# Moving the first feed-forward rows, the weights' split and the last pieces within the seam of a two-part graph-attention kernel

## The chip, the cores and the metric

One Trainium2 chip, one core. The metric is device microseconds of one launch. A core has five engines that run their own instruction streams and meet at semaphores: TensorE (PE: matmuls and transposes into PSUM), VectorE (DVE), ScalarE (ACT), GpSimd (POOL) and SyncE (SP, which issues all DMAs of this kernel). Each engine takes its instructions in order; a wait on a semaphore holds everything behind it on that engine.

## The reference, cut to what matters

Thirty-two graphs of 256 nodes with 512 features, 8 heads of 64. All arithmetic is float32.

```python
h = jnp.maximum(_layernorm(x), 0.0)                         # "pe" below
edge = _attn(lin(h, n2e_q), lin(h, n2e_k), lin(h, n2e_v), adj.transpose)
edge = _ln(edge + h, norm1_g, norm1_b)
node = _attn(lin(h, e2n_q), lin(edge, e2n_k), lin(edge, e2n_v), adj)
node = _ln(h + node, norm2_g, norm2_b)
f = gelu(lin(node, ffn_w1, ffn_b1))                         # 512 -> 2048
out = _ln(node + lin(f, ffn_w2, ffn_b2), norm3_g, norm3_b)  # 2048 -> 512
return x + out
```

## The kernel before

**Products.** To keep float32 accuracy each operand is split into a high part in the fp32r format (a rounding copy) and a low part (the difference), and each product is three matmuls: high by high, high by low, low by high (`three`, lines 750 to 752; `hidden`, lines 1412 to 1414; `outcome`, lines 1429 to 1431). A split is always a copy on ACT, DVE or POOL and then a subtraction on DVE or POOL.

**Part 1, attention** (`attention_part`). For each of 32 batches there are two attentions: att 1 (nodes to edges) and att 2 (edges to nodes). One attention of one batch is a `Half`; halves of the two attentions alternate. A half works in two quads of four heads. In each quad PE makes scores (`scores`, L819), DVE adds the mask and finds the maxima (`maxima`, L1067), ACT takes exponentials (`exps`, L945), PE transposes the probabilities (L827), ACT and DVE split them (`probs_hi` L953, `probs_lo` L1073), and PE weighs the values (`weigh_values`, L844 and L845). While DVE and ACT work on the maxima and exponentials, PE fills the time with the projections of a later half, its "side": eight groups j in two pieces c. Groups 0 and 1 turn the input rows (L771), 2 to 5 are queries and keys, 6 and 7 values. Which piece goes where in a half is written out by hand in `SIDE_PIECES`, `END_PIECES` and `LAST_PIECES`: one tuple per quad, of three places: before the transposes of the probabilities, before the weighing, and in the middle of the weighing. The matching `..._SPLITS` say where ACT and DVE split the groups.

The end of the part is its own pattern: the last edges half (att 1, batch 31), the half before the last (att 2, batch 30, `end`), then `project(end.side)`, which does the groups of `BETWEEN` outside any half, then the last half (att 2, batch 31). Rows of a finished half go DVE (`head_rows` L295), POOL (`residual` L306), DVE (`row_moments` L313), POOL (`row_power` L323, `normalise` L330), and SP stores them (`store_node` L337) and waits until they have landed.

**Part 2, feed-forward** (`feed_forward_part`). 16 passes of 512 rows. A pass makes 16 steps f: `hidden(f)` 12 matmuls of 512 columns, gelu on ACT (L1480), split on DVE (L1530, L1532), `outcome(f-1)` 12 matmuls of 512 columns into four accumulators. Its input rows come back from memory in 32 by 32 blocks (`load_blocks` L1303), are turned by DVE (L1494), scaled by ACT (L1459), and split by DVE (L1500, L1502). For pass 0 the blocks are loaded in attention (`load_z_blocks`, L647), but the turning, scaling and splitting stands at the start of part 2. Between the two parts all engines meet once (L346).

**Weights of part 2** (`FeedWeights`). 16 halves, eight of w1 and eight of w2, each 512 KB, split into high and low parts which lie in the region "matrices" over the weights and tiles of attention that are no longer used. A half is loaded by SP into a stage, copied by ACT (`feed_hi`, L987 in part 1, L1464 in part 2) and subtracted by DVE (`feed_lo`, L1156 and L1507). There are two stages, so the load of half m waits for the split of half m-2. Halves 0 to 7 (all of w1) are split in attention, 8 to 15 in pass 0, one after each gelu; PE waits for them in `outcome` at even f.

Of the kernel before, what the change touches and what calls it, by code (L numbers as in the profile page):

```python
# [12 lines left out]
P = 128  # L13
# [15 lines left out]
BLOCK = 32  # L29

# [40 lines left out]
class FeedWeights:  # L71
# [10 lines left out]
    FIRST = PARTS  # L82
    AT_QUADS_EDGES = {0: (0,), 1: (1,)}
    AT_QUADS_BEFORE = {0: (2,), 1: (3, 4)}
    AT_GROUPS = {1: 5, 4: 6, 5: 7}

    def __init__(self, nc, ctx, w1, w2):
        self.region = ctx.enter_context(nc.sbuf_tensor("matrices", [P, 2 * self.PARTS * self.SIZE], F32R))
        self.w1_dram, self.w2_dram = w1, w2
        self.staged = [ctx.enter_context(nc.semaphore(f"feed_staged{i}")) for i in range(2)]  # L90
# [116 lines left out]
class Rows:  # L207
# [3 lines left out]
    def __init__(self, nc, ctx):  # L211
# [5 lines left out]


# [13 lines left out]
        self.adj_raw = nc.alloc_sbuf_tensor_at("adj_raw", [P, NT, N], F32, offset=place + 4 * (DC + 2) * N)  # L232
        self.heads_part, self.heads_t = sb("heads_part", [P, N]), [sb(f"heads_t{i}", [P, N]) for i in range(2)]
# [5 lines left out]
        self.gain2_c, self.bias2_c, self.b1_c = sb("gain2_c", [P, DC]), sb("bias2_c", [P, DC]), sb("b1_c", [P, FT])  # L239

# [15 lines left out]
        self.s_z_blocks = sem("z_blocks_loaded")  # L256
        self.s_passed = {"sp": sem("rows_passed_sp"), "dve": sem("rows_passed_dve")}
# [74 lines left out]

    def store_node(self, sp, half, node_rows):
# [9 lines left out]
def attention_part(nc, x, adj, adj_t, w, columns, bv1_row, bv2_row, peeled_rows, node_rows, ff_columns, feed, late):  # L343


    with ExitStack() as ctx:  # L346
# [27 lines left out]
        q_hi = {a: sb(f"q{a}_hi", [P, PAIRS, N], F32R) for a in (1, 2)}  # L374
        q_lo = {a: sb(f"q{a}_lo", [P, PAIRS, N], F32R) for a in (1, 2)}
        k_hi = {a: sb(f"k{a}_hi", [P, PAIRS, N], F32R) for a in (1, 2)}
        k_lo = {a: sb(f"k{a}_lo", [P, PAIRS, N], F32R) for a in (1, 2)}
# [8 lines left out]
        pe = [sb(f"pe{i}", [P, NT, D]) for i in range(2)]  # L386
# [106 lines left out]
        def _(sp):  # L493
# [39 lines left out]
            def load_feed(*halves):  # L533

                for m in halves:
                    if m >= 2:
                        sp.wait_ge(feed.hi_ready, m - 1)
                        hold(sp, s_passed["sp"])
                        sp.wait_ge(feed.lo_ready, m - 1)
                        hold(sp, s_passed["sp"])  # L540
# [34 lines left out]
            def half(h):  # L575
                if h.att == 2:
# [5 lines left out]
                    if h.is_last:  # L582
                        load_z_blocks()
# [1060 lines left out]
```

## Time and profile before

| | us |
|---|---|
| median of 3 runs | 3404.39 |
| lowest and highest run | 3401.18, 3404.52 |
| the profiled execution | 3396.5 |
| its span, from the first to the last instruction | 3394.7 |

| engine | busy us | share of the span |
|---|---|---|
| PE | 3314.7 | 98% |
| DVE | 2270.0 | 67% |
| ACT | 1504.1 | 44% |
| POOL | 1478.5 | 44% |

Attention ends on PE at 1933 us of the span and feed-forward follows. A row of the timeline gives start, duration, engine, line, operation, tiles and shapes, and in brackets how long the engine stood idle before it and what ended that. A row of a table of stretches gives the stretch, its length, each engine's busy time with its count of instructions, the granted TensorE clock as a share of 2.4 GHz, the DMA share and GB/s. A row of a table of groups gives count, busy time and mean duration. The wait for a semaphore is put down to the last one that came.

### The profile page before, as it was taken

What the parts mean: (1) busy time and instruction counts of PE and PEld (TensorE: products, weight loads), DVE (VectorE), ACT (ScalarE), POOL (GpSimd) and SP (SyncE); (2) the same over time, 40 slices, a digit from 0 to 9 for tenths busy, and PEclk for the clock granted to TensorE, in tenths of its full rate; (3) what the DMA queues carried; (4) which work ended last, traced back from release to release, by engine and by line L of the source; (5) the groups of instructions that cost most, each with busy time, mean ns of one, the idle gap of its engine ahead of it and who ended that gap; (6) DMA issues with size and microseconds to landing.
All of it is one profiled execution on the core that took longest, in us unless ns stands there. A gap on an engine that the chain in (4) does not pass through costs nothing. (4 is left out here: it accounts for less than half of the span.)

```text
span 3394.7 us, 61446 instructions
## 1 busy us (share of the span) xinstructions
PE 3314.7 (98%) x21584; PEld 2928.1 (86%) x21584; DVE 2270.0 (67%) x5757; ACT 1504.1 (44%) x4136; POOL 1478.5 (44%) x1125
## 2 busy tenths in 40 slices
PE   6899999999999999999999799999999999999997
PEld 5899999999999999999999678888888888888886
DVE  5688888888888888888888744444444444444443
ACT  4566666666666666666666521111111111111110
POOL 1265555555555555555655233333333332222224
PEclk8999999999999999999999899999999999999999
DMA  3122323232222223232232421111111111111110
GB/s 115 44 73 75 77 73 76 70 78 73 73 73 75 74 73 79 69 82 70 73 79 74 122 73 50 50 50 50 49 49 49 49 49 32 39 40 45 41 50 25
DMA packets 521789, 217.49 MB, mean 64 GB/s; under 512 B 385472, under 2 KB 465344, under 8 KB 521536
## 3 DMA queue, kind: packets, MB, share of 16 engines
q1 hardware_dynamic: 521536, 214.24, 23.9%
q8 instruction: 144, 2.36, 0.3%
q14 instruction: 109, 0.89, 0.1%
HBM read 148.14 MB, written 66.06 MB: 63 GB/s over the span
## 5 line engine op out<-in xcount | busy, mean ns | idle before, releaser
L750 PE MATMUL proj_ps<-matrices 128*128 128x256 f32 (+1 forms) x2560 | 805.4, 315 | 7.2 <-DVE matrices L1041 7.1
L752 PE MATMUL proj_ps<-matrices 128*128 128x256 f32 (+1 forms) x2560 | 781.4, 305 | 0.0
L751 PE MATMUL proj_ps<-matrices 128*128 128x256 f32 (+1 forms) x2560 | 781.2, 305 | 0.0
L1480 ACT ACTIVATE hid<-hid_ps,b_c 128x512 f32<-128x512 f32 x256 | 175.9, 687 | 1186.2 <-PE hid_ps L1414 1186.2
L1530 DVE CAST hid_hi<-hid 128x512 fp32r<-128x512 f32 x256 | 151.7, 593 | 763.1 <-ACT hid L1480 763.1
L750 PEld LDWEIGHTS proj_ps<-matrices 128*128 128x128 f32 x2560 | 489.9, 191 | 40.7 <-issue 8.6
L752 PEld LDWEIGHTS proj_ps<-matrices 128*128 128x128 f32 x2560 | 489.7, 191 | 21.7
L751 PEld LDWEIGHTS proj_ps<-matrices 128*128 128x128 f32 x2560 | 490.6, 192 | 15.9
L945 ACT ACTIVATE probs<-quad_ps,neg_max 128x256 f32<-128x256 f32 x1024 | 468.7, 484 | 78.0 <-DVE neg_max L1067 69.1
L1429 PE MATMUL out_ps<-matrices,hid_hi 128*128 128x512 f32 x1024 | 405.6, 396 | 6.5 <-DVE hid_lo L1532 6.5
L1067 DVE CUSTOM_DVE_ANT_0 quad_ps<-quad_ps,mask 128x256 f32<-128x256 f32 x1024 | 402.1, 459 | 13.0 <-POOL mask L665 8.7
L1412 PE MATMUL hid_ps<-z_t_hi,matrices 128*128 128x512 f32 x1024 | 406.2, 397 | 4.5 <-DVE z_t_lo L1502 4.5
L1414 PE MATMUL hid_ps<-z_t_hi,matrices 128*128 128x512 f32 x1024 | 404.3, 395 | 0.0
L1431 PE MATMUL out_ps<-matrices,hid_lo 128*128 128x512 f32 x1024 | 404.3, 395 | 0.0
L1413 PE MATMUL hid_ps<-z_t_lo,matrices 128*128 128x512 f32 x1024 | 403.3, 394 | 0.0
L1430 PE MATMUL out_ps<-matrices,hid_hi 128*128 128x512 f32 x1024 | 403.2, 394 | 0.0
L1373 POOL TENSOR_TENSOR rstd<-var,neg_half 128x4 f32<-128x4 f32 x16 | 16.3, 1018 | 827.2 <-DVE var L1546 827.2
L1073 DVE TENSOR_TENSOR probs_t_lo<-quad_ps,probs_t_hi 128x512 fp32r<-128x512 f32 x512 | 338.2, 682 | 4.3 <-ACT probs_t_hi L953 4.3
L267 ACT ACTIVATE heads_part<-heads_ps 64x256 f32<-64x256 f32 x512 | 193.8, 379 | 282.2 <-DVE heads_t L277 183.7
L953 ACT ACTIVATE probs_t_hi<-quad_ps 128x512 fp32r<-128x512 f32 x512 | 269.0, 652 | 2.2
L330 POOL TENSOR_SCALAR rows<-rows,row_mv,row_rstd 128x512 f32<-128x512 f32 x128 | 266.9, 2093 | 6.7
L827 PE MATMUL quad_ps<-ident,probs 128*128 128x128 f32 x2048 | 251.4, 276 | 13.0 <-ACT probs L945 12.9
(112 smaller groups left out, 6700.6 us busy)
## 6 DMA issues: line engine op xcount, KB each, us to landing
pe<-x SPq DMA_DIRECT2D x32, 512.0 KB, 3.5
pe_rows<-pe SPq DMA_DIRECT2D x32, 512.0 KB, 2.8
pe_again<-pe_rows SPq DMA_DIRECT2D x32, 512.0 KB, 3.9
node_rows<-rows SPq DMA_DIRECT2D x64, 256.0 KB, 2.6
z_blocks<-node_rows SPq DMA_DIRECT2D x64, 256.0 KB, 4.3
z<-node_rows SPq DMA_DIRECT2D x16, 1024.0 KB, 6.8
xr<-x SPq DMA_DIRECT2D x16, 1024.0 KB, 8.1
out<-xr SPq DMA_DIRECT2D x64, 256.0 KB, 2.0
```

The lines of the kernel that those rows point to most:

```text
L750: mm(out, stat_hi, mov_hi, start=first, stop=False)
L751: mm(out, stat_hi, mov_lo, start=False, stop=False)
L752: return mm(out, stat_lo, mov_hi, start=False, stop=last)
L945: last = act.activation(probs[:, u % QUAD, t, :], quad_ps[u % QUAD][:, t * N:(t + 1) * N], ACT.Exp, bias=neg_max[:, u % QUAD, t:t + 1], sc ...
L1067: last = dve.tensor_tensor_reduce(s, s, mask[h.slot][:, t, :], -SCALE, 3e38, ALU.add, ALU.min, neg_max[:, u % QUAD, t:t + 1])
L1073: dve.tensor_tensor(probs_t_lo[:, u % QUAD, :, :].rearrange("p t n -> p (t n)"), quad_ps[u % QUAD][:, :], probs_t_hi[:, u % QUAD, :, :].re ...
L1412: mm(o, feed.w1(0, d, f), z_t_hi[:, d, :], start=d == 0, stop=False)
L1413: mm(o, feed.w1(0, d, f), z_t_lo[:, d, :], start=False, stop=False)
L1414: last = mm(o, feed.w1(1, d, f), z_t_hi[:, d, :], start=False, stop=d == DC - 1)
L1429: mm(o, hid_hi[f % 2][:, s], feed.w2(0, f), start=f == 0, stop=False)
L1430: mm(o, hid_hi[f % 2][:, s], feed.w2(1, f), start=False, stop=False)
L1431: last = mm(o, hid_lo[f % 2][:, s], feed.w2(0, f), start=False, stop=f == FT - 1)
```

## The change

Five things are changed together.

- **First rows.** Turning (`z_turn`), scaling (`z_raw`) and splitting (`z_split`) of the input of pass 0 move from the start of part 2 into part 1: DVE turns them in `project` between the halves, after a k split each, ACT scales them in the last half after its first quad, POOL splits them in the last half between residual and row power. Their tiles lie over `pe` and over the q and k tiles of the slot that the last half doesn't use. The blocks are loaded one half earlier.
- **Weights.** The halves are split in the order of `ORDER`: first the four first halves of w1 (for steps 0 to 7), then w2 halves and second halves of w1 as they are first used. Four are split in part 1 (`FIRST = 4`), twelve in pass 0, one after each gelu. PE waits for the second halves of w1 at step 8. In pass 0 SP issues three loads of halves before the blocks of pass 1.
- **Last edges.** Groups 0 and 1 of the last half's side move from between the halves into the second quad of the half before.
- **Last values.** Piece (6, 0) moves from the last half to between the halves, and (6, 1), (7, 0), (7, 1) all stand in the last half's first place.
- **Offset.** A tile "between" fills the space so that tiles of attention and of feed-forward begin at the weights' offset within 2 KB.

```diff
@@ pieces by hand @@
-END_PIECES = [([(2, 0), (2, 1), (3, 0)], [(3, 1)], []), ([], [], [])]
-END_SPLITS = [([2], [3], []), ([], [], [])]
-LAST_PIECES = [([(6, 0), (6, 1), (7, 0)], [(7, 1)], []), ([], [], [])]
-LAST_SPLITS = [([6], [7], []), ([], [], [])]
-
-BETWEEN = [0, 1, 4, 5]
+END_PIECES = [([(2, 0), (2, 1), (3, 0)], [(3, 1)], []), ([], [(0, 0), (0, 1), (1, 0), (1, 1)], [])]
+END_SPLITS = [([2], [3], []), ([], [0, 1], [])]
+LAST_PIECES = [([(6, 1), (7, 0), (7, 1)], [], []), ([], [], [])]
+LAST_SPLITS = [([6, 7], [], []), ([], [], [])]
+
+BETWEEN_PIECES, BETWEEN_SPLITS = [(4, 0), (4, 1), (5, 0), (5, 1), (6, 0)], [4, 5]
@@ FeedWeights @@
-    FIRST = PARTS
-    AT_QUADS_EDGES = {0: (0,), 1: (1,)}
-    AT_QUADS_BEFORE = {0: (2,), 1: (3, 4)}
-    AT_GROUPS = {1: 5, 4: 6, 5: 7}
+    ORDER = [0, 2, 4, 6, 8, 9, 10, 1, 3, 11, 5, 7, 12, 13, 14, 15]
+    FIRST = 4
+    AT_QUADS_EDGES = {0: (0,), 1: (1, 2)}
+    AT_QUADS_END = {1: (3,)}
...
+    def place(self, i):
+        if i < self.FIRST:
+            return (1, 1) if i == 1 else (0, max(i, 1))
+        return 2 + i % 2, (i - self.FIRST) // 2 + 1
+    def count(self, m):
+        return self.ORDER.index(m) + 1
@@ Rows: tiles @@
+        self.z_t = sb("z_t", [P, DC, ROWS])
+        self.pe = [nc.alloc_sbuf_tensor_at(f"pe{i}", [P, NT, D], F32, offset=place + i * 4 * NT * D) for i in range(2)]
+        self.z_t_hi, self.z_t_lo = sb("z_t_hi", [P, DC, ROWS], F32R), sb("z_t_lo", [P, DC, ROWS], F32R)
+        self.qk = [nc.alloc_sbuf_tensor_at(n, [P, PAIRS, N], F32R, offset=place + i * 4 * PAIRS * N)
+                   for i, n in enumerate(("q2_hi", "q2_lo", "k2_hi", "k2_lo"))]
...
+        sb("between", [P, (nc.sbuf_base - start) % ROW_STEP and (ROW_STEP - (nc.sbuf_base - start) % ROW_STEP) // 4])
@@ Rows: steps @@
+    def z_turn(self, dve, r, c):
+        if c == 0:
+            dve.wait_ge(self.s_z_blocks, (r + 1) * 16 * (P // BLOCK))
+        dve.transpose(self.z_t[:, c, :], self.z_blocks[:, c, :]).then_inc(self.s_z_turned, 1)
+    def z_raw(self, act, r, c):
+        act.wait_ge(self.s_z_turned, r * DC + c + 1)
+        act.activation(self.z_t[:, c, :], self.z_t[:, c, :], ACT.Identity, bias=self.bias2_c[:, c:c + 1],
+                       scale=self.gain2_c[:, c:c + 1]).then_inc(self.s_z_raw, 1)
+    def z_split(self, engine, r, c):
+        engine.wait_ge(self.s_z_raw, r * DC + c + 1)
+        engine.tensor_copy(self.z_t_hi[:, c, :], self.z_t[:, c, :]).then_inc(self.s_z_hi, 1)
+        engine.wait_ge(self.s_z_hi, r * DC + c + 1)
+        engine.tensor_tensor(self.z_t_lo[:, c, :], self.z_t[:, c, :], self.z_t_hi[:, c, :].bitcast(F32), ALU.subtract)\
+            .then_inc(self.s_z_lo, 1)
@@ part 1, SP @@
-                    if m >= 2:
-                        sp.wait_ge(feed.hi_ready, m - 1)
...
+                    if i >= 2:
+                        sp.wait_ge(feed.lo_ready, max(i - 1, 1) + (i == 3))
...
-                else:
-                    load_feed(5, 6, 7)
...
-                    if h.is_last:
-                        load_z_blocks()
                     if h.is_before_last:
-                        load_feed(2)
+                        load_feed(3)
...
                     if h.is_before_last:
-                        load_feed(3, 4)
+                        load_z_blocks()
...
-                        load_feed(1)
+                        load_feed(1, 2)
@@ part 1, POOL, half @@
                     late.residual(pool, h.before, pe_again if h.before.att == 2 else pe[h.before.par])
+                    if h.is_last:
+                        for c in range(DC):
+                            late.z_split(pool, 0, c)
                     late.row_power(pool, h.before)
@@ part 1, ACT, half @@
+                    if h.is_last and q == 0:
+                        for c in range(DC):
+                            late.z_raw(act, 0, c)
@@ part 1, DVE, project @@
+                for j in BETWEEN_SPLITS if side.late else range(GROUPS):
                     project_lo(side, j)
...
+                    if side.late:
+                        dve.wait_ge(feed.lo_ready, feed.FIRST)
+                        for c in (0, 1) if j == BETWEEN_SPLITS[0] else (2, 3):
+                            late.z_turn(dve, 0, c)
@@ part 2, SP, pass 0 @@
+                    if isinstance(r, int) and r == 0:
+                        for i in range(feed.FIRST + 2, feed.FIRST + 5):
+                            load_feed(i)
                     sp.wait_ge(f_turned, (r + 1) * DC)
                     load_blocks(r + 1)
                     if isinstance(r, int) and r == 0:
-                        for m in range(feed.FIRST + 2, feed.HALVES):
-                            load_feed(m)
+                        for i in range(feed.FIRST + 5, feed.HALVES):
+                            load_feed(i)
@@ part 2, PE @@
+                    if isinstance(r, int) and r == 0 and f == FT // 2:
+                        pe_eng.wait_ge(feed.hi_ready, feed.count(2 * d + 1))
+                        pe_eng.wait_ge(feed.lo_ready, feed.count(2 * d + 1))
...
-                    pe_eng.wait_ge(feed.hi_ready, feed.FIRST + f // 2 + 1)
-                    pe_eng.wait_ge(feed.lo_ready, feed.FIRST + f // 2 + 1)
+                    pe_eng.wait_ge(feed.hi_ready, feed.count(2 * DC + f // 2))
+                    pe_eng.wait_ge(feed.lo_ready, feed.count(2 * DC + f // 2))
@@ part 2, ACT @@
             def setup():
-                for c in range(DC):
-                    rows_raw(0, c)
                 late.heads_across(act, last_rows, PAIRS - 1)
-                feed_hi(feed.FIRST)
-                feed_hi(feed.FIRST + 1)
...
-                    if isinstance(r, int) and r == 0 and feed.FIRST + 2 + f < feed.HALVES:
-                        feed_hi(feed.FIRST + 2 + f)
+                    if isinstance(r, int) and r == 0 and feed.FIRST + f < feed.HALVES:
+                        feed_hi(feed.FIRST + f)
@@ part 2, DVE @@
             def setup():
-                rows_turn(0, 0)
-                for c in range(DC):
-                    if c + 1 < DC:
-                        rows_turn(0, c + 1)
-                    rows_split(0, c)
                 late.heads_sum(dve, last_rows, PAIRS - 1)
-                feed_lo(feed.FIRST)
...
-                        if feed.FIRST + 1 + f < feed.HALVES:
-                            feed_lo(feed.FIRST + 1 + f)
+                        if feed.FIRST + f < feed.HALVES:
+                            feed_lo(feed.FIRST + f)
```

## Rows read from the trace of the kernel before

**Rows 1.** The page, first part: busy time, share of the span, instructions.
```profile
PE 3314.7 (98%) x21584; PEld 2928.1 (86%) x21584; DVE 2270.0 (67%) x5757; ACT 1504.1 (44%) x4136; POOL 1478.5 (44%) x1125
```
**Rows 2.** Timeline of PE, 1874 to 2000: start, us, what [idle before].
```profile
1887.81 3.85 PE L827 MATMUL quad_ps<-ident,probs 128*128 128x128 f32 x16 [4.83 <-ACT probs L945]
...
1899.44 0.36 PE L750 MATMUL proj_ps<-matrices 128*128 128x256 f32 x1 [2.94 <-DVE matrices L1041]
...
1908.80 0.39 PE L819 MATMUL quad_ps<-k_hi,q_hi 64*128 64x256 f32 x2 [1.89 <-issue]
...
1920.14 0.36 PE L844 MATMUL heads_ps<-probs_t_hi,v 128*128 128x256 f32 x1 [1.75 <-issue]
...
1925.55 0.65 PE L827 MATMUL quad_ps<-ident,probs 128*128 128x128 f32 x4 [1.65 <-ACT probs L945]
...
1937.07 0.47 PE L1412 MATMUL hid_ps<-z_t_hi,matrices 128*128 128x512 f32 x1 [3.73 <-DVE z_t_lo L1502]
...
1959.29 0.77 PE L1429 MATMUL out_ps<-matrices,hid_hi 128*128 128x512 f32 x1 [6.49 <-DVE hid_lo L1532]
```
**Rows 3.** Stretches: length, busy PE, PEld, DVE, ACT, POOL, granted clock, DMA.
```profile
1899.44:1908.80 9.36, 7.47 (x50) 7.30 (x50) 4.65 (x7) 4.21 (x7) 0.00 (x0) 0.82 0.47 144
...
1933.33:1946.63 13.30, 8.81 (x25) 6.20 (x25) 10.95 (x20) 7.88 (x10) 0.10 (x1) 0.74 0.85 310
1946.63:1964.55 17.92, 11.43 (x42) 8.91 (x40) 7.02 (x9) 3.84 (x5) 4.25 (x3) 0.73 0.71 166
1964.55:2036.90 72.35, 72.35 (x312) 58.71 (x311) 32.67 (x42) 15.32 (x21) 24.47 (x15) 1.00 0.18 59
```
**Rows 4.** Timeline of DVE: the split of a weights half.
```profile
1884.57 1.23 DVE L1156 TENSOR_TENSOR matrices<-pe,matrices 128x1024 fp32r<-128x1024 f32 x1
```
**Rows 5.** Timeline of POOL: a split in pairs, residual, power, normalisation.
```profile
1783.34 0.61 POOL L707 CAST matrices<-turned 128x512 fp32r<-128x512 f32 x1 [5.08 <-DVE turned L1104]
...
1785.27 0.61 POOL L707 CAST matrices<-blocks 128x512 fp32r<-128x512 f32 x1
...
1918.33 2.51 POOL L306 TENSOR_TENSOR rows<-rows,pe_again 128x512 f32<-128x512 f32 x2 [26.05 <-DVE rows L295]
1922.77 0.72 POOL L323 TENSOR_TENSOR row_rstd<-row_var,neg_half 128x2 f32<-128x2 f32 x1 [1.93 <-DVE row_var L319]
1923.59 4.13 POOL L330 TENSOR_SCALAR rows<-rows,row_mv,row_rstd 128x512 f32<-128x512 f32 x2
```
**Rows 6.** Timeline of SP's queue at the seam; issues from 1800 to 2000.
```profile
1927.83 1.27 SPq L337 DMA_DIRECT2D node_rows<-rows  x2
1934.12 0.91 SPq L1314 DMA_DIRECT2D xr<-ffn_w  x2
...
node_rows<-rows SPq DMA_DIRECT2D x8, 256.0 KB, 2.6
```
**Rows 7.** ACT's wait for a weights half; SP's queue; issues of weights halves.
```profile
1956.33 1.06 ACT L1464 ACTIVATE matrices<-xr 128x1024 fp32r<-128x1024 f32 x1 [11.46 <-DMA xr<-ffn_w]
...
1939.29 12.22 SPq L1303 DMA_DIRECT2D z_blocks<-node_rows  x4
...
xr<-ffn_w SPq DMA_DIRECT2D x8, 512.0 KB, 3.7
```
**Rows 8.** Timeline of DVE in pass 0: the hidden rows' low part, twice.
```profile
1974.59 0.69 DVE L1532 TENSOR_TENSOR hid_lo<-hid,hid_hi 128x512 fp32r<-128x512 f32 x1
...
1986.56 1.66 DVE L1532 TENSOR_TENSOR hid_lo<-hid,hid_hi 128x512 fp32r<-128x512 f32 x1
```
**Rows 9.** Groups of PE by shape, 1400 to 1900 and 2040 to 3370.
```profile
L752 PE MATMUL proj_ps<-matrices 128*128 128x512 f32 x134 | 52.4, 391 | 0.0
...
L845 PE MATMUL heads_ps<-probs_t_lo,matrices 128*128 128x256 f32 x144 | 35.9, 283 | 0.0
...
L845 PE MATMUL heads_ps<-probs_t_lo,v 128*128 128x256 f32 x136 | 33.6, 282 | 0.0
...
L1412 PE MATMUL hid_ps<-z_t_hi,matrices 128*128 128x512 f32 x959 | 378.8, 395 | 0.0
```

More of the change, by code:

```diff
@@ L385, in attention_part @@
                   2: place(NT, H * P).rearrange("p t (h n) -> p t h n", h=H)}
-        pe = [sb(f"pe{i}", [P, NT, D]) for i in range(2)]
+        pe = late.pe
         pe_again, blocks, turned, adj_raw = late.pe_again, late.blocks, late.turned, late.adj_raw
@@ L884, in project @@
             def project(side):
-                for j in BETWEEN if side.late else range(GROUPS):
-                    side_piece(side, j, 0)
-                    side_piece(side, j, 1)
+                for j, c in BETWEEN_PIECES if side.late else [(j, c) for j in range(GROUPS) for c in range(2)]:
+                    side_piece(side, j, c)
             def side_pieces(h, q, place):
@@ L983, in setup, with feed_hi @@
                 act.wait_ge(s_biases, 2)
-            def feed_hi(m):
-                act.wait_ge(feed.staged[m % 2], 16 * (m // 2 + 1))
-                act.activation(feed.half(m, 0), feed_stage[m % 2], ACT.Copy).then_inc(feed.hi_ready, 1)
+            def feed_hi(i):
+                at, loads = feed.place(i)
+                act.wait_ge(feed.staged[at], 16 * loads)
+                act.activation(feed.half(feed.ORDER[i], 0), feed_stage[at], ACT.Copy).then_inc(feed.hi_ready, 1)
             def project(side):
-                for j in BETWEEN if side.late else range(GROUPS):
+                for j in BETWEEN_SPLITS if side.late else range(GROUPS):
                     project_hi(side, j)
@@ L1152, in setup, with feed_lo @@
                 dve.tensor_copy(bias_parts[:, 0:1], neg_half[:, 0:1]).then_inc(s_biases, 1)
-            def feed_lo(m):
-                dve.wait_ge(feed.hi_ready, m + 1)
-                dve.tensor_tensor(feed.half(m, 1), feed_stage[m % 2], feed.half(m, 0).bitcast(F32), ALU.subtract).then_inc(feed.lo_ready, 1)
+            def feed_lo(i):
+                m, at = feed.ORDER[i], feed.place(i)[0]
+                dve.wait_ge(feed.hi_ready, i + 1)
+                dve.tensor_tensor(feed.half(m, 1), feed_stage[at], feed.half(m, 0).bitcast(F32), ALU.subtract)\
+                    .then_inc(feed.lo_ready, 1)
             def project(side):
-                for j in BETWEEN if side.late else range(GROUPS):
+                for j in BETWEEN_SPLITS if side.late else range(GROUPS):
                     project_lo(side, j)
-                    if side.batch == B - 1 and j in feed.AT_GROUPS:
-                        feed_lo(feed.AT_GROUPS[j])
+                    if side.late:
+                        dve.wait_ge(feed.lo_ready, feed.FIRST)
+                        for c in (0, 1) if j == BETWEEN_SPLITS[0] else (2, 3):
+                            late.z_turn(dve, 0, c)
                     if side.batch == 0 and j == 1:
```

106 lines of the change are left out of this document (49 added, 57 removed).

## Prediction

> **What bounds the kernel now.** I read the page's first part, then the table of stretches, then the timeline of TensorE (PE) around the seam between attention and feed-forward, and last what the other engines did there. The page says that PE is busy 98% of the span [rows 1]; from there only two things can move the time: the few places where PE stands still, and its pace. The change touches the last two attention halves and feed-forward pass 0, so I read only the stretches around 1850 to 2040 us. There PE is idle in seven places of over 1 us [rows 2]: 4.83, 2.94, 1.89, 1.75, 1.65, 3.73 and 6.49, together 23.3 us. After the long ones the granted clock falls: the stretches of rows 3 show 0.82, 0.74 and 0.73, against 1.00 afterwards, which is the 2.4 GHz level; the others mix it with the level of 1.2. At 1.00 a matmul of 512 columns takes 0.232 us (72.35 us for 312 [rows 3]), at the low level nearly twice that, so idle time is paid for a second time behind the gap. The reader should see that the last two gaps, before the first hidden product and before the second outcome, lie in feed-forward, and that every gap is ended by DVE, ACT or a semaphore hand-over, never by PE's own work. All times below are places in the trace of before.
>
> **Weights split in another order.** Feed half 2 is now split a quarter earlier (end of the last edges half), half 3 at the end of the next half, and the three splits between the halves go. One split costs DVE 1.23 us [rows 4] and stood right before the maxima that end the 4.83 us gap. It moves 15 us up the same chain of maxima, exponentials and splits, which has little slack there: about 1.1 us later at 1871 and 1.2 us earlier at 1885. I count 0; were the slack larger, it would give back up to 1.2 us, were there none, it would cost as much.
>
> **Last edges turned earlier.** The eight 128x128 transposes (1.03 us in all, 1895.46 to 1896.49) go from between the halves to before the last values are weighed; their splits on ACT and DVE run beside that weighing. In before PE waited 2.94 us for the second split. Now: transposes of probabilities and heads end at about 1892.4, the turning takes 1.7 (clock still low), the weighing 2.0, so the first k projection starts at 1896.2 instead of 1899.44. POOL's rows for it are ready at 1889.8, before PE arrives. The stretch 1899.44 to 1908.80 ran at 0.82 because of that gap [rows 3]: its 48 matmuls of 256 columns took 7.5 us, and at half of 0.232 and a little they take 5.8. First values piece (6,0) then covers 1.4 us of the wait for the k split, 1.89 us before, about 0.5 after. Scores of the last half start at 1904.0, not 1908.80: **4.8 us** earlier. DVE's four new transposes of z between the k splits end at 1905.1, when the first maxima could start at 1904.9: 0.2, and PE has three pieces to do before it wants them. They wait on loads that are issued some 25 us earlier, by SP after the residual of the half before.
>
> **Values placed anew.** All three remaining pieces stand ahead of the transposes, so the 1.75 us wait for the last values split [rows 2] goes; the splits stand now ahead of DVE's four probability splits, which makes PE wait about 1.0 in pieces. But the second quad hangs on another chain: head rows, POOL's residual, DVE's moments, heads sum, maxima, exponentials. It started at 1918.33 with the residual [rows 5] and starts 4.9 us earlier, no more. So PE's attention ends at 1928.4 instead of 1933.33, **4.9 us** earlier, with a wider gap in place of the 1.65. ACT's four affine steps (z_raw) fall into the time in which ACT waits for that heads sum: 1914.5 to 1917.4, and ACT is wanted at 1918.6. Cost 0; up to 2.9 if the slack is not there.
>
> **The new wait: POOL and SP at the seam.** POOL splits z now. The nearest rows are its split of a same-sized tile: a pair every 1.93 us (1783.34 to 1785.27 [rows 5]), so four pairs take 7.7 us, between the residual (ends 1915.9) and the normalisation. Queued behind are the power (0.8 with its hand-over), the normalisation (4.13 [rows 5]), the bias, and on SP the store of the node rows, which SP waits for to land: 1915.9 + 7.7 + 0.8 + 4.1 = 1928.5, the second store is issued at 1929.3 and lands 2.6 us later [rows 6], 1931.9; POOL itself ends at 1931.1. All engines start feed-forward together (SP at 1934.12 [rows 6], 0.3 after the last one ended), so feed-forward starts at about 1932.3: only **1.8 us** earlier, PE standing idle for 4 us before it. Bounds: 1929.0 if POOL and the store were hidden (3.3 better), 1935.5 if POOL took as long for a pair as for a normalisation of one tile and a half (3 worse). I take the value of the same-sized rows.
>
> **No turning of z in feed-forward.** In before the two first hidden products and their wait lasted from 1934.12 to 1946.63, 12.5 us. After: 0.3 to the first matmul, 24 x 0.232 = 5.6, and the low clock after a 4 us gap, 2.9 (as after the 6.49 us gap, where it stayed low from 1959.29 to 1965.1): 8.8, **3.7 us** less.
>
> **The wait for a weights half on ACT.** ACT stood 11.46 us for a load [rows 7] that SP issued only after four z loads which took 12.22 us to issue, and the second gelu stood behind it: the 6.49 us gap, with low clock behind. In after no load stands ahead of gelu 1 but halves 4 and 5, issued first thing, and each later half is split after its gelu, one per 5.57 us. From 1946.63 to the third hidden product (1964.55) before took 17.9 us; ideal is 0.4 + 36 x 0.232 = 8.8: **9.1 us** less. Check of each half against a landing of 3.7 [rows 7], 1.06 on ACT and 1.22 on DVE: half 4 is split at 1941.1 and wanted at 1941.7; half 6 may land 2 us late behind the 4 MB of start loads, which delays ACT but not PE; halves 7 to 10 have 4 us to spare.
>
> **The half with no slack.** Half 11 is wanted by the fourth group of hidden product 8. In that time POOL runs its twelve z and x steps, and DVE's split of hidden takes 1.66 us instead of 0.69 [rows 8]; it comes out at 1981.3 where PE wants it at 1980.1: a new gap of **1.2 us** (bounds 0 and 2.5). The Trainium skill ("SBUF — State Buffer", section "SBUF: two separate sides") says that DVE instructions with two SBUF inputs and GpSimd share one port pair as an exclusive lock. The rows agree: only instructions of that kind or copies within SBUF grew. By the rule the z splits moved to POOL could suffer too, but DVE's work beside them reads PSUM, and by it the sum would stay.
>
> **Tiles at another offset.** Everything placed after the weights moves within its 2 KB. Values read from the weights' region and from outside it take the same, 283 and 282 ns [rows 9], so 0. Both ends: the values projection, both operands within the region, takes 391 ns against 395 in feed-forward; 4 ns on 6144 feed-forward matmuls is 25 us, either way.
>
> **Sum.** 1.8 + 3.7 + 9.1 - 1.2 = 13.4 us (the 4.8 and 4.9 lie inside the first term, eaten by POOL and SP). The profiled execution took 3396.5 us, a span of 3394.7 and 1.8 around it; it would take 3383.1. It lies 7.9 below the median of the runs, 3404.4, so I subtract from that: **3391.0 us**.
>
> **Rivals.** (a) The halves come late after all: twelve instead of eight are loaded in pass 0, ACT takes them in order, and one late landing like that of rows 7 brings back a gap of 6.5 with 2.9 of low clock: 13.4 - 9.4 = 4.0, 3400.4. For it: the start loads are the same and the halves come one by one, each waiting for the one two before; against it: the z loads, which held SP, now come after three halves. (b) Slower: the offset. If a moving and a stationary operand at the same place in their 2 KB step get in each other's way, every matmul of feed-forward pays; from 13.4 / 6144 = 2.2 ns each the gain is gone, and at the 4 ns of rows 9 the kernel takes 3415.6. Against it: the two equal forms of rows 9, and that the values projection, with both operands at the weights' offset, is not the slower one. (c) The same in the other direction, 3366. (d) POOL as the bound: a pair takes 3 us, or DVE's maxima hold it up; feed-forward starts at 1936.0, 3.7 later, and the gain falls to 9.7: 3394.7. (e) It doesn't do what it says: the turning waits for POOL's rows in PE's order and pushes the weighing; then the gap moves up, but POOL and the store set the seam anyway and at most 1.5 is lost.
>
> **How the numbers follow.** Forecast with its bounds (gain 8 to 20: all seam bounds, the clock's 2.9 and the 0 to 2.5 of half 11) and (d), (e): 0.76. (a): 0.13. (b): 0.06. (c): 0.05. About 0.2%, 6.8 us, is what a measurement of this kernel can tell from no change. Faster than 3397.6: most of the forecast and (c), 0.74; within: (a) and the weak end of the forecast, 0.19; slower: (b) and unknown, 0.07. The range goes from a gain of 21 to one of 3: 3383 to 3401.
>
> **What would show it.** Right: PE's first k projection follows the weighing with no gap over 0.5; a gap of about 4 us at the seam, ended by the common start, with SP's store or POOL's bias the last to end; first hidden product with no wait on z; no wait on ACT for a weights load over 3 us before the fourth gelu; a gap near 1 us before hidden product 8; 512-column matmuls of feed-forward at 395 ns as in rows 9. Wrong: ACT waiting over 5 us for a load, another mean of the feed-forward matmuls, or feed-forward starting later against PE's end than 6 us.

## The result, and the profile after

The changed kernel takes 3349.95 us (median of 4 runs, 3349.4 to 3350.73), the kernel before 3404.1 beside it (3401.18 to 3404.52): a ratio of 0.9843, 95% interval 0.9826 to 0.986. It is faster, by 54 us instead of the forecast 13, and outside the range of 3383 to 3401. The profiled execution took 3349.4 us, a span of 3347.6, which is 47.1 less than the span of before; the other 7 us of the 54 are the place of before's profiled execution below its median, which the prediction named. They are scatter of before: in a later set its runs reach from 3395.68 to 3404.4 with a median of 3398.39, beside 3350.38 for the changed kernel, 48 us apart.

Four stretches, read from the starts of matmuls in both timelines of PE, hold the whole difference of the spans. A group of 12 matmuls is a product; the order is hidden 0, hidden 1, outcome 0, hidden 2, outcome 1, hidden 3, and so on.

| stretch | before | after | gain | forecast |
|---|---|---|---|---|
| to the common start of feed-forward | 1934.12 | 1932.35 | 1.8 | 1.8 |
| from there to outcome 0 | 12.87 | 8.06 | 4.8 | 3.7 |
| from there to hidden 3 | 17.56 | 8.26 | 9.3 | 9.1 |
| from there to PE's last matmul | 1411.93 | 1380.66 | 31.3 | -1.2 |

The first three are the seam: 15.9 against 14.6 foretold. The fourth holds the surprise: two thirds of the gain lie in the 1400 us of feed-forward behind pass 0's first steps, where the change, apart from the weights' splits in pass 0, does little but move tiles.

PE's row of the page, against [rows 1]: the same 21584 instructions, 38 us less busy time.

```profile
PE 3276.9 (98%) x21584; PEld 2919.7 (87%) x21584; DVE 2269.5 (68%) x5749; ACT 1503.6 (45%) x4136; POOL 1493.1 (45%) x1133
```

The table of stretches, PE alone, in the middle of feed-forward; first before, then after. Columns: stretch, length, PE's busy time with its count, granted clock, DMA share, GB/s.

```profile
2000.00:2400.00 400.00, 400.00 (x1726) 1.00 0.16 44
2400.00:2800.00 400.00, 400.00 (x1726) 1.00 0.19 52
```
```profile
2000.00:2400.00 400.00, 400.00 (x1766) 1.00 0.18 50
2400.00:2800.00 400.00, 400.00 (x1766) 1.00 0.19 52
```

In both PE never stops and the granted clock is 1.00, yet 1766 matmuls pass instead of 1726: 226.5 ns each instead of 231.8 by these counts, 226.7 instead of 232.0 from start to start. Over 6144 matmuls 5.3 ns are 32 us. The groups of PE by shape say the same of single matmuls, 2040 to 3330 us, after (count, busy time, mean ns of one); before has 393 to 395 in all six, as L1412 in [rows 9].

```profile
L1464 PE MATMUL hid_ps<-z_t_hi,matrices 128*128 128x512 f32 x944 | 367.2, 389 | 0.0
L1465 PE MATMUL hid_ps<-z_t_lo,matrices 128*128 128x512 f32 x944 | 367.2, 389 | 0.0
...
L1481 PE MATMUL out_ps<-matrices,hid_hi 128*128 128x512 f32 x952 | 370.4, 389 | 0.0
```

The seam after, PE's timeline, to be read against [rows 2]: of the seven gaps of over 1 us three are left.

```profile
1888.07 0.66 PE L873 MATMUL quad_ps<-ident,probs 128*128 128x128 f32 x4 [3.65 <-ACT probs L990]
...
1903.61 0.39 PE L865 MATMUL quad_ps<-k_hi,q_hi 64*128 64x256 f32 x2 [0.51 <-issue]
...
1920.45 3.85 PE L873 MATMUL quad_ps<-ident,probs 128*128 128x128 f32 x16 [3.70 <-ACT probs L990]
...
1932.65 0.47 PE L1464 MATMUL hid_ps<-z_t_hi,matrices 128*128 128x512 f32 x1 [4.41 <-PEq L394]
...
1978.70 0.47 PE L1464 MATMUL hid_ps<-z_t_hi,matrices 128*128 128x512 f32 x1 [0.63 <-DVE matrices L1542]
...
1985.31 0.47 PE L1481 MATMUL out_ps<-matrices,hid_hi 128*128 128x512 f32 x1 [0.24 <-DVE matrices L1542]
```

And what sets the 4.41: POOL's timeline and SP's queue, against [rows 5] and [rows 6]. The four pairs of z splits stand between residual and power, POOL ends with the bias at 1930.66, and everything starts at 1932.35, behind SP's store.

```profile
1913.15 2.52 POOL L337 TENSOR_TENSOR rows<-rows,pe_again 128x512 f32<-128x512 f32 x2 [20.43 <-DVE rows L326]
1915.62 0.61 POOL L376 CAST z_t_hi<-z_t 128x512 fp32r<-128x512 f32 x1
...
1917.53 0.61 POOL L376 CAST z_t_hi<-z_t 128x512 fp32r<-128x512 f32 x1
...
1923.25 0.72 POOL L354 TENSOR_TENSOR row_rstd<-row_var,neg_half 128x2 f32<-128x2 f32 x1
1924.07 4.14 POOL L361 TENSOR_SCALAR rows<-rows,row_mv,row_rstd 128x512 f32<-128x512 f32 x2
1928.18 2.48 POOL L736 TENSOR_TENSOR pe_again<-pe_again,bv_row 128x512 f32<-128x512 f32 x2
...
1928.31 1.27 SPq L385 DMA_DIRECT2D node_rows<-rows  x2
1932.35 0.90 SPq L1360 DMA_DIRECT2D xr<-ffn_w  x2
```

### The profile page after: what moved, and what is told of

It reads as the page before. It is cut to its first block and busy times, and to the rows that moved or that the text cites. A ratio compares the mean times of both kernels' runs of the same rounds, so it can differ in the third digit from the quotient of the medians.

```text
span 3347.6 us, 61433 instructions
## 1 busy us (share of the span) xinstructions
PE 3276.9 (98%) x21584; PEld 2919.7 (87%) x21584; DVE 2269.5 (68%) x5749; ACT 1503.6 (45%) x4136; POOL 1493.1 (45%) x1133
## 5 line engine op out<-in xcount | busy, mean ns | idle before, releaser
L1464 PE MATMUL hid_ps<-z_t_hi,matrices 128*128 128x512 f32 x1024 | 399.1, 390 | 5.0 <-PEq L394 4.4
L1466 PE MATMUL hid_ps<-z_t_hi,matrices 128*128 128x512 f32 x1024 | 399.1, 390 | 0.0
L1481 PE MATMUL out_ps<-matrices,hid_hi 128*128 128x512 f32 x1024 | 398.5, 389 | 0.3 <-DVE matrices L1542 0.2
L1482 PE MATMUL out_ps<-matrices,hid_hi 128*128 128x512 f32 x1024 | 398.4, 389 | 0.0
L873 PE MATMUL quad_ps<-ident,probs 128*128 128x128 f32 x2048 | 251.2, 276 | 14.6 <-ACT probs L990 14.4
```

The costliest lines, as they stand in the source:

```text
L1464: mm(o, feed.w1(0, d, f), z_t_hi[:, d, :], start=d == 0, stop=False)
L1466: last = mm(o, feed.w1(1, d, f), z_t_hi[:, d, :], start=False, stop=d == DC - 1)
L1481: mm(o, hid_hi[f % 2][:, s], feed.w2(0, f), start=f == 0, stop=False)
L1482: mm(o, hid_hi[f % 2][:, s], feed.w2(1, f), start=False, stop=False)
```

## The experiments on the place of the tiles

Two theories stood against each other. P: the pace of a feed-forward matmul depends on where its two operands lie within their 2 KB, which the filler tile changed. Q: the pace comes with the new streams and waits (fewer collisions on semaphores, another order of loads). By the addresses of the built kernels, the weights' region begins at 1152 within 2 KB in both; in before all feed-forward tiles begin at 1024, 128 bytes less, in after at 1152, the same place.

**e1_no_between.** After without the filler: the z tiles stay at 1152, the hidden tiles fall back to 1024.

```diff
-        sb("between", [P, (nc.sbuf_base - start) % ROW_STEP and (ROW_STEP - (nc.sbuf_base - start) % ROW_STEP) // 4])
```

> The changed kernel without its filling tile: q, k, v of one slot, probabilities and the hidden tiles begin again 128 bytes before the weights' offset (1024 against 1152 within 2 KB), while the first rows' tiles z_t stay at the weights' offset, since they lie before the filling tile. Theory P (place: a 512-column matmul is slower when its two operands differ in their place within 2 KB): the hidden products (w1 by z_t) stay at the 390 ns of the changed kernel, the outcome products (hidden by w2) go back to 394 to 396 ns; 3072 matmuls by 5.2 ns, 16 us: about 3366. Theory Q (the new stream of pass 0 and its waits changed the pace): both stay at 390, 3350.

Measured: 3378.32 us (3377.59 to 3381.84), ratio 0.9936 [0.9919, 0.9952], with before at 3402.51. One tile of 128 bytes, which nothing reads or writes, is worth 28 us. Its groups by shape, same window:

```profile
L1480 PE MATMUL out_ps<-matrices,hid_hi 128*128 128x512 f32 x929 | 367.9, 396 | 0.0
...
L1463 PE MATMUL hid_ps<-z_t_hi,matrices 128*128 128x512 f32 x931 | 366.3, 393 | 0.0
...
L1464 PE MATMUL hid_ps<-z_t_lo,matrices 128*128 128x512 f32 x932 | 362.2, 389 | 0.0
```

Q falls. The outcome, whose hidden operand is displaced, is as slow as in before. The hidden product is slow in part although its own operands lie right: from one start to the next its first seven matmuls take 224 to 236 ns, the next four 227. So a slow product also costs the one behind it something, which made the loss larger than the 16 us that P had expected from one product in two. Hidden 1 of a pass bears this out: it follows hidden 0 and no outcome, and its matmuls take 226 to 227 ns from the first on.

**e2_before_ff_128.** Before, with 128 bytes ahead of the feed-forward tiles, nothing else.

```diff
+        sb("shift", [P, 32])
         z = [sb("z0", [P, RT, D]), late.z1]
```

> The kernel before with one unused tile of 128 bytes ahead of the feed-forward tiles, so that these alone begin at the weights' offset; attention and the seam are untouched. Theory P: both feed-forward products go from 395 to 389 or 390 ns, 6144 matmuls by 5.2 ns, 32 us: about 3372. Theory Q: no change, 3404 and 395 ns. If attention has a part of the gain, the result is short of 32 us under P.

Measured: 3364.86 us (3362.64 to 3366.86), ratio 0.9895 [0.9878, 0.9911]. All six lines fall to 389 ns; the stretch from hidden 3 to the end takes 1379.46 us. This one part, alone, gives two thirds of the gain of the whole change. Groups of PE by shape:

```profile
L1415 PE MATMUL hid_ps<-z_t_hi,matrices 128*128 128x512 f32 x950 | 369.6, 389 | 0.0
...
L1431 PE MATMUL out_ps<-matrices,hid_hi 128*128 128x512 f32 x948 | 368.8, 389 | 0.0
```

**e3_z640_hid384 and e4_z64_hid256.** Before, with the z tiles and the hidden tiles each put at another place by unused tiles ahead of them (numbers for e3; e4 has 16 and 48 words).

```diff
+        sb("shift_z", [P, 160])
         z_t = sb("z_t", [P, DC, ROWS])
...
+        sb("shift_hid", [P, 448])
         hid = [sb(f"hid{i}", [P, ROWS]) for i in range(2)]
```

> The kernel before with z_t moved by 640 bytes (512 beyond the weights' offset) and the hidden tiles by 384 (256 beyond it). Under P with a step of 2 KB both products stay at about 395 ns; with a step of 512 bytes the hidden products are at 390 and the outcome products at 395; with a step of 256 both are at 390. Under Q both stay at 395.

> The kernel before with z_t moved by 64 bytes (64 before the weights' offset) and the hidden tiles by 256 (128 beyond it). Under P with steps of 128 bytes or more the outcome products stay at about 395 unless the sign matters, and the hidden products lie between 390 and 395 if the loss grows with the distance, or at 395 if any difference costs the same. Under Q both stay at 395.

Measured, one execution each: e3 3371.22 us, e4 3401.25 us, beside a median of 3402.51 for before. Neither product lies at the weights' place in e3, and both are fast. Groups of PE by shape, first e3:

```profile
L1417 PE MATMUL hid_ps<-z_t_hi,matrices 128*128 128x512 f32 x948 | 369.3, 390 | 0.0
...
L1432 PE MATMUL out_ps<-matrices,hid_hi 128*128 128x512 f32 x944 | 367.3, 389 | 0.0
```

e4, by 64 bytes less and by 128 more than the weights:

```profile
L1417 PE MATMUL hid_ps<-z_t_hi,matrices 128*128 128x512 f32 x927 | 365.7, 394 | 0.0
...
L1432 PE MATMUL out_ps<-matrices,hid_hi 128*128 128x512 f32 x922 | 364.4, 395 | 0.0
```

**e5_all_128.** Is it the tile's own place, or the difference to the weights? Before, with 128 bytes ahead of the weights' region: everything moves, differences stay.

```diff
+        ctx.enter_context(nc.sbuf_tensor("shift", [P, 32], F32))
         self.region = ctx.enter_context(nc.sbuf_tensor("matrices", [P, 2 * self.PARTS * self.SIZE], F32R))
```

> Kernel before, with a 128-byte tile ahead of the weights' region: the weights and every tile behind them move by 128 bytes together, so the feed-forward tiles lie at 1152 within their 2 KB as in the changed kernel, but still 128 bytes less than the weights (now 1280). Theory P (what counts is the difference between the places of the two operands): feed-forward matmuls stay at 393 to 395 ns and the time at that of before, about 3402 us. Rival R (what counts is the tiles' own place): 389 to 390 ns, about 3367 us.

Measured: 3399.68 us (8 runs), ratio 0.9994 [0.9983, 1.0004], all six lines at 393 to 396 ns. Groups of PE by shape:

```profile
L1413 PE MATMUL hid_ps<-z_t_hi,matrices 128*128 128x512 f32 x925 | 365.9, 396 | 2.1 <-issue 2.1
...
L1430 PE MATMUL out_ps<-matrices,hid_hi 128*128 128x512 f32 x921 | 363.7, 395 | 0.0
```

The tiles lie where they are fast in after, and are slow: their own place doesn't decide it, and the difference to the weights accounts for it. One rival is left: e5 moved the weights too, to 1280, and no run has weights and tiles together at a place other than 1152. That an equal place is fast everywhere is argued, not shown.

**e6_z512_hid160.** Which differences? As e3, with 128 and 424 words.

> Kernel before, with the z tiles 384 bytes and the hidden tiles 32 bytes beyond the weights' place in the 2 KB (so far: 512, 256 and 0 fast, -128, -64 and +128 slow). Theory P256 (only differences that are multiples of 256 bytes are fast): both products slow, 393 to 395 ns, about 3402 us. Rival D (slow only near a difference of 128, fast from 256 on and at nearly 0): both fast, 389 to 390 ns, about 3368 us. If one of the two products is fast and the other slow, about 3385 us, and the one tells which difference is enough.

Measured: 3398.76 us in one execution; both products are slow. Groups of PE by shape:

```profile
L1417 PE MATMUL hid_ps<-z_t_hi,matrices 128*128 128x512 f32 x928 | 365.4, 394 | 0.0
...
L1432 PE MATMUL out_ps<-matrices,hid_hi 128*128 128x512 f32 x924 | 364.6, 395 | 0.0
```

All kernels in one table. The difference is the place of the tile less that of the weights' region, in bytes within 2 KB; mean ns of hidden (high by high) and outcome (high by high) from the groups by shape; the last column, hidden 3 to PE's last matmul, leaves out attention, whose end lies up to 4.2 us apart between executions of equal attention code (1932.25 in e2, 1936.49 in e3). In e3 and e5 it holds one stop of PE, of 2.27 and 2.05 us, with 3.4 us at the lower clock level behind it.

| kernel | z | hidden rows | ns hidden | ns outcome | us |
|---|---|---|---|---|---|
| before | -128 | -128 | 395 | 395 | 1411.9 |
| e5 | -128 | -128 | 396 | 395 | 1417.1 |
| e4 | -64 | 128 | 394 | 395 | 1414.9 |
| e6 | 384 | 32 | 395 | 395 | 1413.3 |
| e1 | 0 | -128 | 393 | 396 | 1408.3 |
| e3 | 512 | 256 | 390 | 389 | 1383.3 |
| e2 | 0 | 0 | 389 | 389 | 1379.5 |
| after | 0 | 0 | 389 | 389 | 1380.7 |

Differences of 0, 256 and 512 are fast, but for e1's hidden product with its slow neighbour; -128, -64, 32, 128 and 384 are slow. In e4 and e6 both products are slow on their own account: all 12 of their matmuls stay above 227 ns, where e1's hidden product comes back to 227 after seven. The stationary operand (the 128x128 one, 512 bytes wide) steps by 512 through its tile, so its place within 512 bytes is the same in every matmul. That fits with what the steps show: each of the 12 matmuls of a product keeps its own time within 1.2 ns over steps 2 to 13. What in the chip makes it so, no run shows. The Trainium skill ("SBUF — State Buffer", section "SBUF: two separate sides") says that PE, unlike DVE and GpSimd with their shared pair, never waits on anyone at its ports. The runs don't contradict that for other engines, since the slow pace is the same in every pass. But a matmul takes 5 ns more or less here by the places of PE's own two operands, and that measurement decides.

## The experiments on the seam

The second question was whether the 15.9 us of the seam came by the steps foretold. The same code near attention's end starts up to 3.4 us apart between executions (1888.07 in after, 1891.44 in e10), so places are told from the start of the transposes in the quad before (behind the gap of 3.6 to 3.7 us, 1888.07 in after). From there after takes 44.28 us to the common start, and 44.01 in e11_after_again, the same kernel once more beside e7, e9 and e8. The runs of e7 and e9 overlap with those of e11, so what these two show rests on the places in the traces, not on the medians.

> The changed kernel itself, as the measure for the runs beside it. All theories: 3349 to 3351 us, feed-forward starts at 1932.3 to 1932.4.

Measured: 3350.38 us (3349.66 to 3352.2).

**e7_edges_between.** After, with the last edges turned between the halves again.

```diff
-END_PIECES = [([(2, 0), (2, 1), (3, 0)], [(3, 1)], []), ([], [(0, 0), (0, 1), (1, 0), (1, 1)], [])]
-END_SPLITS = [([2], [3], []), ([], [0, 1], [])]
-BETWEEN_PIECES, BETWEEN_SPLITS = [(4, 0), (4, 1), (5, 0), (5, 1), (6, 0)], [4, 5]
+END_PIECES = [([(2, 0), (2, 1), (3, 0)], [(3, 1)], []), ([], [], [])]
+END_SPLITS = [([2], [3], []), ([], [], [])]
+BETWEEN_PIECES, BETWEEN_SPLITS = [(0, 0), (0, 1), (1, 0), (1, 1), (4, 0), (4, 1), (5, 0), (5, 1), (6, 0)], [0, 1, 4, 5]
...
-                    if side.late:
+                    if side.late and j >= 4:
                         dve.wait_ge(feed.lo_ready, feed.FIRST)
-                        for c in (0, 1) if j == BETWEEN_SPLITS[0] else (2, 3):
+                        for c in (0, 1) if j == 4 else (2, 3):
```

> Changed kernel, but the last edges are turned and split between the two halves again, as before; nothing else. Theory (the second quad, POOL's rows and the store all hang on the scores of the last half, so they move with them): PE waits 2 to 3 us for the splits with a low clock behind, the residual on POOL and the common start of feed-forward come 4 to 5 us later, 3354 to 3355 us. Rival (the time is eaten by the wait at the seam): start of feed-forward within 1 us of 1932.35, 3350 to 3351 us.

Measured: 3352.85 us (3351.11 to 3353.85), 2.5 more than e11. PE's gap is back, residual and start come 3 us later, counted from the same transposes (28.08 against 25.08 for the residual, 47.28 against 44.28 for the start). Timelines of PE and POOL:

```profile
1888.55 3.85 PE L873 MATMUL quad_ps<-ident,probs 128*128 128x128 f32 x16 [3.65 <-ACT probs L990]
...
1899.21 0.35 PE L796 MATMUL proj_ps<-matrices 128*128 128x256 f32 x1 [1.98 <-DVE matrices L1088]
...
1916.63 2.53 POOL L337 TENSOR_TENSOR rows<-rows,pe_again 128x512 f32<-128x512 f32 x2 [23.42 <-DVE rows L326]
...
1935.83 0.10 POOL L1403 MEMSET neg_half<- 128x4 f32 x1 [1.69 <-POOLq L394]
```

The rival falls: nothing of it is eaten at the seam. The size was 3 and not 4 to 5. Of the 5.5 us by which the last half's transposes come earlier in after (21.39 us behind those before, against 26.85), 3.0 are the edges. The other 2.5 belong to what e7 keeps. They are not the values: e9, which puts these back, has the transposes at 21.07, as e11 at 21.10. That leaves mainly the three splits of weights halves less between the halves. In e7's trace what is left shows as a gap of 1.98 instead of 2.94 and as a granted clock of 1.00 instead of 0.82 in the k projections behind it; no run undoes them alone.

**e9_values_before.** After, with the last values placed as before.

```diff
-LAST_PIECES = [([(6, 1), (7, 0), (7, 1)], [], []), ([], [], [])]
-LAST_SPLITS = [([6, 7], [], []), ([], [], [])]
-BETWEEN_PIECES, BETWEEN_SPLITS = [(4, 0), (4, 1), (5, 0), (5, 1), (6, 0)], [4, 5]
+LAST_PIECES = [([(6, 0), (6, 1), (7, 0)], [(7, 1)], []), ([], [], [])]
+LAST_SPLITS = [([6], [7], []), ([], [], [])]
+BETWEEN_PIECES, BETWEEN_SPLITS = [(4, 0), (4, 1), (5, 0), (5, 1)], [4, 5]
```

> Changed kernel, but the last pieces of values are placed as before: one more is done inside the last half, one between the halves less, and the last split stands behind the transposes again; nothing else. Theory (the last quad hangs on the residual of the half before, not on these pieces): PE's gaps before the last half's scores and before its weighing grow by 1 to 2 us together, while the residual on POOL and the start of feed-forward move by less than 0.7 us: 3349.5 to 3351 us. Rival (the placement is a gain of its own): start 1.5 us later or more, 3351.5 us or more.

Measured: 3352.38 us (3351.35 to 3353.91), 2.0 more than e11. The theory fell: the start comes 46.20 us behind the transposes, 1.9 to 2.2 later, as the rival had it, by a path that neither side had named. The residual doesn't come later (24.74 us behind the transposes, 25.08 in after). But PE weighs late, behind the values split (1.74), and so the head rows and ACT's copies of them come late; ACT's z steps stand behind those, and POOL's first z split, behind its residual, waits for them. Timelines of PE, ACT and POOL:

```profile
1904.47 0.39 PE L865 MATMUL quad_ps<-k_hi,q_hi 64*128 64x256 f32 x2 [1.88 <-ACT k_hi L979]
1915.78 0.36 PE L890 MATMUL heads_ps<-probs_t_hi,v 128*128 128x256 f32 x1 [1.74 <-issue]
...
1917.01 0.77 ACT L298 ACTIVATE heads_part<-heads_ps 64x256 f32<-64x256 f32 x2 [2.33 <-PE heads_ps L891]
1917.80 2.93 ACT L371 ACTIVATE z_t<-z_t,bias_c,gain_c 128x512 f32<-128x512 f32 x4
...
1918.69 0.61 POOL L376 CAST z_t_hi<-z_t 128x512 fp32r<-128x512 f32 x1 [2.22 <-ACT z_t L371]
```

So the new placement of the values is worth 2 us because the z steps behind it are on the way to the store.

**e10_weights_last.** After, with the first two weights halves of pass 0 loaded behind the start loads instead of ahead of them.

```diff
-                load_feed(feed.FIRST)
-                load_feed(feed.FIRST + 1)
                 load(z[0], node_rows, 0, f_z[0])
                 load(xr[0], x, 0, f_x[0])
                 for dst, src in zip((gain2, bias2, gain3, bias3, b2_row), row_vectors):
                     sp.dma_start(dst[:, :], src.to_broadcast([P, D])).then_inc(f_vec, 16)
+                load_feed(feed.FIRST)
+                load_feed(feed.FIRST + 1)
```

> Changed kernel, but at the start of feed-forward the two weights halves are loaded after the z rows, the x rows and the five vectors instead of ahead of them; nothing else. Theory (the order of loads at the seam is what gave back the 9 us of waiting on ACT and PE): the half is issued some 5 us later and lands behind the start loads, ACT waits for it with the next gelu behind it, PE stands still 4 to 7 us before the first or second outcome and runs at the low clock behind that: 3350 + 6 to 10 = 3356 to 3360 us. Rival (the start loads don't gate the halves; the gain comes from the turning alone): within 1 us of 3350.

Measured: 3361.19 us (3360.62 to 3362.44), 11 us more than after. Timelines of PE, of ACT and of SP's queue:

```profile
1952.19 0.77 PE L1481 MATMUL out_ps<-matrices,hid_hi 128*128 128x512 f32 x1 [8.84 <-DVE matrices L1542]
...
1949.73 1.06 ACT L1511 ACTIVATE matrices<-xr 128x1024 fp32r<-128x1024 f32 x1 [8.82 <-DMA xr<-ffn_w]
...
1939.39 23.84 SPq L1360 DMA_DIRECT2D xr<-ffn_w  x5
```

The theory holds, with a wait of 8.8 instead of 4 to 7. The half was issued 4 us after the common start (1935.38) instead of with it, behind the start loads, and ACT waited for it until 1949.73, 10.3 us after the issue, where the median landing in before is 3.7 [rows 7]. By these, some 6.6 us of the delay are the slower landing and 4.0 the later issue. (The 23.84 us in the queue's row hold five loads and the waits between them.) In this change the order of loads on one queue decides 8.8 us of waiting and 11 us of time.

**e8_pool_order.** A version that should beat both: POOL splits one z tile in the time in which it would wait for DVE's moments, the power and the normalisation follow at once, and two tiles come behind; DVE splits the fourth while it waits for ACT's probability copies.

```diff
                     if h.is_last:
-                        for c in range(DC):
-                            late.z_split(pool, 0, c)
+                        late.z_split(pool, 0, 0)
                     late.row_power(pool, h.before)
                     late.normalise(pool, h.before)
+                    if h.is_last:
+                        late.z_split(pool, 0, 1)
+                        late.z_split(pool, 0, 2)
+                        pool.wait_ge(late.s_z_own, 1)
+                        hold(pool, late.s_z_hi)
... DVE, second quad of the last half, behind inverse_sums ...
+                    if q == 1 and h.is_last:
+                        late.z_split_dve(dve)
```

> Changed kernel, but POOL splits one z tile between residual and power and two after the normalisation, and DVE splits the fourth in the time in which it waits for ACT's probability copies; nothing else. Theory (the common start waits for SP's store to land and, just before, for POOL's bias): the store is issued some 6 us earlier, POOL ends 1.9 us earlier, and feed-forward starts when POOL or DVE ends, at 1929.1 to 1929.5 instead of 1932.35; with less low clock behind the shorter gap 3346 to 3347 us. Rival (the store or the shared ports hold it: DVE's split slows POOL's work and delays the last quad): start not before 1931, 3349 to 3350 us.

Measured: 3347.16 us (3345.93 to 3348.12), 3.2 less than e11 beside it (ratio to before 0.9845 [0.9828, 0.9861], e11 0.9856 [0.984, 0.9873]). From the transposes (1890.98) the start comes after 41.27 us, 2.7 to 3.0 earlier, and PE waits 1.85 there instead of 4.41. Timelines of POOL, of SP's queue and of DVE:

```profile
1925.08 0.79 POOL L377 CAST z_t_hi<-z_t 128x512 fp32r<-128x512 f32 x1
1925.96 1.59 POOL L379 TENSOR_TENSOR z_t_lo<-z_t,z_t_hi 128x512 fp32r<-128x512 f32 x1
...
1929.42 2.52 POOL L745 TENSOR_TENSOR pe_again<-pe_again,bv_row 128x512 f32<-128x512 f32 x2
1932.25 0.10 POOL L1418 MEMSET neg_half<- 128x4 f32 x1 [0.31 <-POOLq L403]
...
1925.23 1.27 SPq L394 DMA_DIRECT2D node_rows<-rows  x2
...
1925.44 0.97 DVE L387 TENSOR_TENSOR z_t_lo<-z_t,z_t_hi 128x512 fp32r<-128x512 f32 x1
```

The theory holds: the store is out of the way and POOL's bias is now last, 0.31 before the start. The two splits that ran side by side on DVE and POOL grew, 1.59 instead of 1.27 and 0.97 instead of the 0.69 that DVE's low part of the hidden rows takes. The Trainium skill ("SBUF — State Buffer", section "SBUF: two separate sides") has DVE instructions with two SBUF inputs and GpSimd hold the shared ports in turn. The rows agree that they hinder each other, by 0.32 and 0.28 us; each lies a little below the time for which the one ahead was still under way (0.45 and 0.43).

## Why the prediction was wrong

**The step that failed** is "Tiles at another offset": taken as 0, it measured 32 us in the trace (1411.93 against 1379.46 in e2). The medians of e2 and before lie 37.6 apart; the 5 more are scatter as far as the record shows (before's profiled execution lies 6.0 below that median, e2's 2.2 below its own, and e2's first hidden product starts 1.4 earlier). The working had the right number, as a bound: 4 ns on 6144 matmuls, from L752 with both operands in the weights' region at 391 against L1412 at 395 [rows 9]. It chose the value from the wrong pair. The 256-column weighing of values (283 and 282 ns) shows no effect in either kernel, whatever its operands' places, so its rows say nothing about 512 columns. The pair that differed in just what the change alters, both operands at one place or not, with the same shape, was the one to be nearest to. The likeliest case by those rows was rival (c), 3366, which was given 0.05. It holds the forecast's 13.4 and 24.6 for the pace, and even it was 16 above the 3350 measured: the pace and pass 0 gave 7.9 more (5.3 ns and not 4), the seam 1.3, and 7 are the scatter of before. The argument of rival (b), that the values projection with both operands at the weights' offset is not the slower one, spoke for (c) in so many words and wasn't drawn out.

**The seam** came to the foretold sum, 15.9 for 14.6; its steps held with the differences named here.

- Weights split in another order: 0 expected; the two quads around it take 15.08 and 12.86 us from transposes to transposes, 15.10 and 12.94 in before.
- Last edges: k projections without the gap of 2.94, scores of the last half at 1903.61 where 1904.0 stood. The cause was too narrow, as e7 shows: 3.0 are the edges, 2.5 come, as far as the runs tell, with the splits of weights halves that left this place, which had been counted at nothing. That the place came out so near is in part luck.
- Values placed anew: PE's attention ends at 1928.2 (foretold 1928.4) with a gap of 3.70 in place of the 1.65 [rows 2]. That the placement matters by the z steps (e9) wasn't seen: "cost 0; up to 2.9 if the slack is not there" was the right bound, on an edit that made the slack.
- POOL and SP as the new wait: pairs every 1.91 (1.93 foretold), start at 1932.35 (1932.3), PE idle 4.41 (4). e8, with another order on POOL and one split handed to DVE, starts 2.7 to 3.0 earlier, so POOL's chain did set it. The prediction's worse bound of 1935.5 doesn't follow from its words: 3.1 us a pair would have given 1937.0, not 1935.5.
- No turning in feed-forward: 4.8 instead of 3.7. The first two products took 7.1 us from the first matmul to the transposes behind them, 8.5 foretold: the low clock cost 1.7, not 2.9, and each matmul 5 ns less. The stretch to outcome 0 takes in these transposes, 0.6 in after and 0.4 in before.
- ACT's wait: 9.3 instead of 9.1. ACT's longest wait for a half is 2.77; e10 brings 8.82 back by the order of loads alone, so rival (a) was a real mechanism that this order avoids.
- Half 11: a gap of 0.63 in hidden product 8, 1.2 foretold, and 0.24 more in outcome 8, for the half after it.

By these terms alone the kernel would have come to 3404 - 15 = 3389 us, inside the range. The range failed since it left (c) out.

## What to carry to other kernels

When a change moves tiles, list for each matmul the difference between the places of its two operands, and look for two groups of one shape that differ in nothing else: 4 ns on a matmul of 390 is a term of the sum as soon as there are thousands of them. A filler of 128 bytes is a cheap thing to try, and its effect is read from the mean of one line within a steady stretch, free of the scatter of whole runs. At a seam where all engines meet, write down who arrives last and what stands ahead of his last step; here another order of four splits on POOL, with one of them handed to DVE, was worth 3 us, and the order of loads on one queue 11.

## What the runs showed of the hardware that was not expected

- In these kernels' feed-forward a 512-column fp32r matmul starts 226.7 ns after the one ahead of it when its two operands lie 0, 256 or 512 bytes apart within their 2 KB, and 232 to 233 ns at differences of -128, -64, 32, 128 and 384. The granted clock is 1.00 in both.
- The slow pace is no noise: in before the 12 matmuls of a product take 228 to 241 ns in a fixed pattern, the same within 1 ns in steps 2 to 13 of the passes. The pattern is another at some differences (231 to 233 ns for e4's hidden product). In the fast kernels all take 226 to 227.
- A slow product disturbs the next: in e1 the first seven matmuls of a well-placed product take 224 to 236 ns before they settle at 227, and hidden 1, which follows a fast product, shows none of it.
- Matmuls of 256 columns show nothing of it: the weighing takes 282 to 283 ns in before and after alike.
